# Second norm in token order, expert outputs scattered by the experts, image sum on VectorE, output stage with its identity in PSUM

## What was changed

In stage A the token tiles are made by a matmul of the image with a matrix that subtracts the mean and holds the gate's columns beside it, so the second norm's sum of squares is taken along the free axis; the scale is applied in the routing. The next image's first norm is issued before the routing of the last one, and the token scatter of an image is issued between the patch copies of the next. A token row has a 129th element, its token number. Stage B scatters each slab's output rows to token rows with four indirect DMAs from GpSimd; stage C loads them with plain DMAs. Its image sum moves from an identity matmul with a ScalarE copy to VectorE. In the output stage the bias is one matmul over 512 columns instead of four over 128, the identity that VectorE multiplies stands in PSUM, and the ring of loads has six places. Both slot buffers are set to zero first, from a small tile.

```diff
+            def scatter(i):
                 pool.wait_ge(slots_ready, i + 1)
-                pool.wait_ge(tok_act, LT * i + LT)
-                pool.wait_ge(zeroed, 64)
-                pool.sem_inc(passed, 1)
+                pool.wait_ge(zeroed, 256)
                 for t in range(TILES):
                     nc.gpsimd.indirect_dma_start(
                         xb, bass.IndirectOffsetOnAxis(ap=sidx[:, t:t + 1], axis=0), ht[:, t], None,
                         bounds_check=SLOTS - 1, oob_is_err=False).then_inc(scattered, 16)
-                pool.wait_ge(scattered, 16 * TILES * i + 16 * TILES)
+                pool.wait_ge(scattered, 16 * TILES * (i + 1))
                 pool.sem_inc(ht_free, 1)
+
+            for i in range(B):
+                pool.wait_ge(normed, LT * (i + 1))
+                for a in range(PR):
+                    if a == 2 and i:
+                        scatter(i - 1)
+                    patches(i, a)
+            scatter(B - 1)
...
+            def centre_strips(i):
+                pe.wait_ge(raw_loaded, 16 * (i + 1))
+                if i:
+                    pe.wait_ge(patch_act, NX4 * i)
+                    pe.wait_ge(sum_act, NS * i)
+
+                def var(t):
+                    pe.wait_ge(squared, LT * i + t + 1)
+                    nc.tensor.matmul(pv[0:LT, :], pick[:, t], sq[:, t % 2], start=(t == 0),
+                                     stop=(t == LT - 1)).then_inc(var_ready, 1)
+
+                for t in range(LT):
+                    if t >= 3:
+                        pe.wait_ge(squared, LT * i + t - 2)
+                    nc.tensor.matmul(PM[t % 3][:], centre[:, 0:P], xr[:, strip(t)], start=True,
+                                     stop=True).then_inc(centred, 1)
+                    if t >= 2:
+                        var(t - 2)
+                var(LT - 2)
+                var(LT - 1)
...
+                    centre_strips(i + 1)
+                pe.wait_ge(setup_v, 5)
+                pe.wait_ge(scaled, PR * (i + 1))
+                for q in range(NG):
+                    pe.wait_ge(x1_ready, LT * i + (TG * q + tiles_of(q) - 1) // 4 + 1)
+                    if q >= 3:
+                        pe.wait_ge(tok_act, NG * i + q - 2)
+                        pe.wait_ge(tok_dve, NG * i + q - 2)
+                    for k in range(tiles_of(q)):
+                        t = TG * q + k
+                        mm = nc.tensor.matmul(group(q)[:, k], xs[:, t * P:(t + 1) * P], centre[:], start=True,
+                                              stop=True)
                     mm.then_inc(tok_psum, 1)
-                for t in range(TILES):
-                    mm = nc.tensor.matmul(bank[4][:, t * E0:(t + 1) * E0], xc[:, t * P:(t + 1) * P], gw[:],
-                                          start=True, stop=True)
-                mm.then_inc(logit_psum, 1)
-
-                pe.wait_ge(chosen, i + 1)
-                o2 = ohb[:].rearrange("p t e -> p (t e)")
-                nc.tensor.matmul(bank[5][:, 0:256], upper[:], o2, start=True, stop=True)
-                nc.tensor.matmul(bank[5][:, 256:512], onesb[:], o2, start=True, stop=True).then_inc(rank_psum, 1)
-                pe.wait_ge(tok_act, LT * i + LT)
+                if i + 1 < B:
+                    factor_strips(i + 1)
...
+                    centred_strips(i + 1)
+                act.wait_ge(x1_ready, LT * (i + 1))
+                for q in range(NG):
+                    act.wait_ge(tok_psum, NG * i + q + 1)
+                    n = tiles_of(q)
+                    nc.scalar.activation(ht[:, TG * q:TG * q + n, 0:P], group(q)[:, :, 0:P], ACT.Copy)
+                    if q >= 3:
+                        act.wait_ge(tok_dve, NG * i + q - 2)
+                    nc.scalar.activation(square[:, q % 3, 0:n], group(q)[:, :, 0:P], ACT.Square).then_inc(tok_act, 1)
+                act.wait_ge(tok_dve, NG * (i + 1))
+                nc.scalar.activation(dev[:], se[:], ACT.Sqrt, bias=eps5[:], scale=1.0 / P).then_inc(tok_dev, 1)
+            exp(B - 1)
...
+                link(nc.vector.tensor_tensor(ht[:, :, 0:P], ht[:, :, 0:P], by_token(dev, [P, TILES, P]), ALU.mult))
...
+                    reciprocal(i + 1)
+                for q in range(NG):
+                    c = slice(TG * q, TG * q + tiles_of(q))
+                    dve.wait_ge(tok_act, NG * i + q + 1)
+                    nc.vector.tensor_copy(lg[:, c], group(q)[:, :, P:])
+                    nc.vector.tensor_reduce(se[:, c], square[:, q % 3, 0:tiles_of(q)], AX.X, ALU.add).then_inc(tok_dve, 1)
+                if i + 1 < B:
+                    norm(i + 1)
+                routing(i)
...
-        SLAB_US = 7.0
...
+        SLAB_US = 8.3
...
+            for n in range(SLABS):
+                pool.wait_ge(y_ready, n + 1)
+                pool.wait_ge(homes, n + 1)
+                for k in range(4):
+                    nc.gpsimd.indirect_dma_start(
+                        yb, bass.IndirectOffsetOnAxis(ap=home[:, n % 4, k:k + 1], axis=0), y[:, n % 2, k], None,
+                        bounds_check=M - 1, oob_is_err=False).then_inc(y_stored[n % 2], 16)
...
+                nc.vector.tensor_scalar(home[:, n % 4], tok[:, n % 4, :, P], float(NOWHERE), None, ALU.add
+                                        ).then_inc(homes, 1)
                 dve.wait_ge(down_psum, n + 1)
                 if n >= 2:
-                    dve.wait_ge(y_stored[n % 2], 16 * (n // 2))
+                    dve.wait_ge(y_stored[n % 2], 64 * (n // 2))
...
-RANKED = (10, 16, 19, 25, 28, 34, 37, 43)
...
+RANKED = (10, 13, 16, 20, 23, 26, 30, 33)
...
+            def outputs(i, q):
+                sp.dma_start(yt[:, q * QT:(q + 1) * QT], yb_d[i][:, q * QT:(q + 1) * QT]).then_inc(y_loaded[q], 16)
...
-            def gather(i):
-                if i:
-                    pool.wait_ge(weighted, PAIRS * i)
-                for t in range(TILES):
-                    n = i * TILES + t
-                    nc.gpsimd.indirect_dma_start(yt[:, t], None, yb,
-                                                 bass.IndirectOffsetOnAxis(ap=slots_all[:, n:n + 1], axis=0)
-                                                 ).then_inc(gathered, 16)
...
-                    nc.tensor.matmul(bank[:], ident[:], xs[:, i % 2, strip(c)], start=True, stop=False)
                     for k in range(4):
-                        mm = nc.tensor.matmul(bank[:, k * P:(k + 1) * P], yc[:, 4 * c + k], ident[:], start=False,
-                                              stop=(k == 3))
+                        mm = nc.tensor.transpose(bank[:, k * P:(k + 1) * P], yc[:, 4 * c + k], ident[:])
...
-                        nc.scalar.activation(xs[:, i % 2, strip(c)], bank("misc")[:], ACT.Copy).then_inc(x2_ready, 1)
...
+                        nc.vector.tensor_tensor(xs[:, i % 2, strip(c)], xs[:, i % 2, strip(c)],
+                                                misc[used_misc[0] % 2][:], ALU.add).then_inc(x2_ready, 1)
...
-    RING, DEEP, BANKS, LAG = 5, 3, 4, 2
+    RING, DEEP, BANKS, LAG = 6, 3, 4, 2
...
+                nc.tensor.matmul(acc[r % BANKS][:], bias[:, c], gt[:, n % 2].rearrange("p k j -> p (k j)"),
+                                 start=True, stop=False)
                 for k in range(K1):
                     t = slice(k * P, (k + 1) * P)
                     for e in range(NE):
-                        nc.tensor.matmul(acc[r % BANKS][:, t], ye[:, r % RING, e, t], diag[:, r % DEEP, NE * k + e],
-                                         start=(e == 0), stop=False)
-                    mm = nc.tensor.matmul(acc[r % BANKS][:, t], bias[:, K1 * c + k], gt[:, n % 2], start=False,
-                                          stop=True)
+                        mm = nc.tensor.matmul(acc[r % BANKS][:, t], ye[:, r % RING, e, t],
+                                              diag[:, r % DEEP, NE * k + e], start=False,
+                                              stop=(k == K1 - 1 and e == NE - 1))
...
-                tt(diag[:, r % DEEP], ident[:].unsqueeze(1).broadcast_to(wide),
+                tt(diag[:, r % DEEP], unit[:, 0:P].unsqueeze(1).broadcast_to(wide),
...
-    xb, yb = scratch("xb_dram", (SLOTS, P)), scratch("yb_dram", (SLOTS, P))
+    xb, yb = scratch("xb_dram", (SLOTS, TW)), scratch("yb_dram", (M, P))
```

More of the change, by code:

```diff
@@ L113 @@
 SLOTS = E0 * CAP
[L116 to L201, removed]
@@ L277, in involution_and_routing @@
[L277 to L284, removed]
+        number = T1("number")
+        blanks = sb("blanks", [P, 2 * TW], F32)
+        PM = [bank[0], bank[4], bank[5]]
+        pv = bank[6]
+        raw_loaded, loaded = sem("raw_loaded"), sem("loaded")
@@ new lines, in involution_and_routing @@
+        consts = sem("consts")
+        setup = sem("setup")
+        setup_v = sem("setup_v")
+        bn_chain = sem("bn_chain")
+        zeroed, blank = sem("zeroed"), sem("blank")
+        gate_psum = sem("gate_psum")
+        centred, squared, var_ready = sem("centred"), sem("squared"), sem("var_ready")
```

(159 more changed lines are left out.)

357 lines of the change are left out of this document (171 added, 186 removed).

## The computation

```python
x = x + _L0_conv_ref(_ln_c(x), L0 conv weights)      # 8 x 128 x 64 x 64; norm over 128 channels; 7x7 involution
y = _L0_ffn_ref(_ln_t(_to_tokens(x)), L0 ffn weights)  # top-1 of 8 experts, capacity 5120 tokens each:
    idx = argmax(softmax(h @ gate_w + gate_b)); pos = running count of idx; kept = pos < C
    buf[idx, pos] = h; ybuf = relu(buf @ w1 + b1) @ w2 + b2
    y = nan_to_num(ybuf[idx, pos] * (prb * kept))
x = x + _from_tokens(y)
x = x + relu(conv3x3(_ln_c(x)) + bias)
x = x + _L1_ffn_ref(_ln_t(_to_tokens(x)), edge_index)  # graph attention over 524288 edges picks 2 of 4
                                                       # experts per token, softmax weights, then add
```

## Where the time went without the edit

| what | value |
|---|---|
| time, median of 3 runs | 8548.14 us (8546.86 to 8549.59) |
| the profiled execution | 8545.2 us, its span 8543.5 us |
| PE, DVE, ACT, POOL busy | 7472.0, 5345.7, 2130.7, 4817.4 us |
| convolution matmuls, L1269, 128x512 | 518.3 us busy in 1152 records |
| expert row gathers, L1099 | 256, 1173 ns each |
| token scatter in stage A, one issue (L377) | 0.97 us and 0.30 us idle |
| expert row gather beside the sort (L1099, 2571 to 2607 us) | 1.90 to 2.02 us and 0.30 us idle |
| PE busy from 2800 to 3600 us | 769 of 800 us |

### One profiled run, no edit

The page is one execution under the profiler, slowest core; times in us unless marked ns, Lnnn a source line. Parts: engine busy times, 40 slices in busy tenths (PEclk is TensorE's granted clock), DMA queues, the critical chain, the costliest instruction groups (busy, mean ns, idle before and its releaser), DMA issues. The chain is left out here.

```text
span 8543.5 us, 101615 instructions
## 1 busy us (share of the span) xinstructions
PE 7472.0 (87%) x36259; PEld 5417.0 (63%) x36259; DVE 5345.7 (63%) x7672; ACT 2130.7 (25%) x4133; POOL 4817.4 (56%) x4761
## 2 busy tenths in 40 slices
PE   7888888699947999949999999999999999999477
PEld 5565556466633444427777777777777777777367
DVE  6656555556667344216777677767777777677577
ACT  4444445344421222101112111211121111111000
POOL 2222333200024765757777777777777777777484
PEclk9999999899978999979999999999999999999789
DMA  3100000122211343354111211121121112111256
GB/s 138 40 31 31 31 30 28 39 100 63 66 53 67 79 82 72 45 64 54 40 41 40 49 40 40 42 49 40 41 47 42 40 40 51 40 40 41 71 193 248
DMA packets 403031, 510.07 MB, mean 60 GB/s; under 512 B 241045, under 2 KB 314190, under 8 KB 380370
## 3 DMA queue, kind: packets, MB, share of 16 engines
q1 hardware_dynamic: 223794, 258.39, 11.3%
q0 software_dynamic: 148160, 84.63, 7.4%
q10 hardware_dynamic: 30816, 163.59, 4.8%
HBM read 246.18 MB, written 263.86 MB: 60 GB/s over the span
## 5 line engine op out<-in xcount | busy, mean ns | idle before, releaser
L1826 POOL DMA_INDIRECT e_row<-rows_dram,e_idx x3328 | 3161.9, 950 | 1022.6 <-issue 1012.0
L1721 PE MATMUL e_found<-e_pieces,e_hot 128*128 128x512 f32 x12288 | 3043.6, 400 | 0.0
L1721 PEld LDWEIGHTS e_found<-e_pieces,e_hot 128*128 128x128 f32 x12288 | 2246.0, 188 | 497.9
L1858 DVE TENSOR_TENSOR e_hot<-e_spread,e_lows 128x1024 fp32r<-128x1024 f32 x770 | 935.2, 1214 | 308.4 <-PE e_spread L1707 301.8
L1883 DVE TENSOR_TENSOR e_prod<-e_found,e_pick 128x512 f32<-128x512 f32 x768 | 530.1, 690 | 802.6 <-PE e_found L1721 794.3
L1888 DVE TENSOR_REDUCE e_row<-e_prod 128x16 f32<-128x512 f32 x768 | 785.2, 1022 | 0.0
L1791 ACT ACTIVATE e_ex<-e_dx 128x512 f32<-128x512 f32 x64 | 38.5, 601 | 2934.9 <-DVEq L1919 2934.9
L1734 PE MATMUL e_bank<-e_h,e_w 128*128 128x512 f32 x1024 | 529.0, 642 | 174.9 <-ACT e_hid L1781 174.9
L377 POOL DMA_INDIRECT xb_dram<-a_so,a_sidx x256 | 250.4, 978 | 687.7 <-DVE a_sidx L661 528.7
L1743 PEld LDWEIGHTS e_bank<-e_w,e_hid 128*128 128x128 f32 x4096 | 503.2, 197 | 103.7 <-issue 103.7
L1269 PE MATMUL c_conv<-c_xp,c_w 128*128 128x512 f32 x1152 | 518.3, 604 | 0.0
(11 more groups left out here) (388 smaller groups left out, 11049.1 us busy)
## 6 DMA issues: line engine op xcount, KB each, us to landing
ys_dram<-e_y ACTq DMA_DIRECT2D x64, 1024.0 KB, 4.0
f_ye<-ys_dram SPq DMA_DIRECT2D x64, 1024.0 KB, 5.5
e_row<-rows_dram,e_idx POOLq DMA_INDIRECT x3328
res_dram<-e_st ACTq DMA_DIRECT2D x64, 768.0 KB, 5.5
xb_dram<-a_taps ACTq DMA_DIRECT2D x4, 5120.0 KB, 42.9
b_tok<-xb_dram SPq DMA_DIRECT2D x80, 256.0 KB, 3.0
yb_dram<-b_y ACTq DMA_DIRECT2D x80, 256.0 KB, 3.4
x_dram<-a_xs SPq DMA_DIRECT2D x9, 2048.0 KB, 6.3
```

The source lines that it names most:

```text
L1721: mm = nc.tensor.matmul(found[k % 2][:].rearrange("p s c -> p (s c)"), hot[:, k % 2, g], pieces[:, q, g].rearrange("p s c -> p (s c)"), st ...
L1826: nc.gpsimd.indirect_dma_start(row[:, s, u], None, rows, bass.IndirectOffsetOnAxis(ap=idx[:, s, u:u + 1], axis=0)).then_inc(gath[s], 16)
L1858: nc.vector.tensor_tensor(hot[:, k % 2], spread[:].unsqueeze(1).broadcast_to([P, HG, P]), lows[:].unsqueeze(2).broadcast_to([P, HG, P]), A ...
```

## A guess before measuring

Step order was taken to bound stage A, TensorE stage B and later stage C, GpSimd's gathers the output stage's end. 8548 - 310 + 55 - 70 - 45 - 55 gives about 8123, put at 8135 us for start-up traffic, range 8030 to 8270.

## Measured

The edit saved 3.2% of the run time.

The changed kernel takes 8273.81 us (median of 4 runs, 8268.1 to 8278.4) where the kernel before takes 8547.5 us (4 runs, 8538.15 to 8549.59). The ratio is 0.9682, 95% interval 0.9665 to 0.9698: 274 us faster. The forecast was 8135 us, 8030 to 8270, so the direction held and the size did not.

What follows compares the result with a forecast made beforehand.

Steps and rivals of the forecast that it cites:

- Stage A, forecast 310 us shorter: Stage A, bound by step order: 42 us saved for each of seven images, about 20 for the last, minus 310 us.
- The start: Start of the kernel: start-up traffic of the larger zero fill, 12 us, taking about 8123 to 8135 us.
- The path from one image's sum to the next tap copy: Stage A: centring overlaps the sum, then token groups 12, scaling 7, routing 16; about 50 us in all, from 105.4.
- The scatter between the patch copies: Stage A: 32 token scatter issues of about 1.28 us, 41 us against 27 us of taps, charged 13 us.
- Stage B, forecast 55 longer: Stage B, TensorE-bound: larger sort portions and four scatters make a slab about 9.1 us instead of 8.4, plus 55 us.
- Head of stage C, forecast 70: Stage C before the first convolution: sort steps moved to stage B leave it, minus 70 us.
- Rest of stage C, forecast 45: Stage C afterwards, TensorE-bound: a 512-column identity matmul in each of 64 strips falls away, minus 45 us.
- Output stage, forecast 55: Output stage: gathers from 1.32 us to nearer 1.0, bias matmuls from 103 us to some 35, minus 55 us.
- The rival of the forecast: Stages A and B: slow slab scatters and 40 us patch holds, about 8730 us; chance 0.03 of slower by over 0.2%.

## Afterwards

### Why the prediction had the direction and missed the size

The kernel became 274 us faster, to 8273.8 us, where 8135 us was forecast with 8270 as the upper bound. The gain is stage C's for the most part: it got 179 us shorter, stage A 60, the output stage 58, and stage B 26 longer. The main cause of the miss is stage A, in three terms.

**Stage A, forecast 310 us shorter, measured 60: the step that failed.**

- *The start.* The forecast gave 12 us for the traffic of a larger zero fill. The first image's sum came 117.5 us later than before, at 307.8 us. The main cause is that ScalarE issues sixteen fills of small packets ahead of the first image's work and is held in their issue for 141 us. With the same fills issued by SyncE the kernel took 8143.1 us, 131 us less, and the first sum came at 164.7 us. With the same bytes in six transfers of wide rows the issue took 3.8 us and the kernel 8209.5 us. So it is many small packets on an engine that has other work, and neither the bytes nor the DMA engines' load.
- *The path from one image's sum to the next tap copy.* The forecast had it at about 50 us instead of 105; it measured 60.4. The failed step is that the next image's centring would overlap the sum. TensorE begins it only behind the sum's last matmuls, at 492.2 us in the third image, and VectorE, done with the sum at 494.5, stands 14.1 us until the centring has ended. From ScalarE's first centring copy to the first token group are 15.3 us that the forecast had at nothing. The token groups took 12.1 us, as forecast. Routing and scaling took 17.9 us where 23 was forecast, the scaling product over 4096 elements 4.4 of them. The other 15.1 us, 9.0 from the first sum to the centring and 6.1 of the next norm's product, are what the forecast left unnamed in its 50.
- *The scatter between the patch copies.* The forecast charged 13 us for it: 41 us of issues against 27 us of taps. It cost 22. From the routing's end, 544.8 us in the third image, it was 49.5 us until the patch sums could start, as some issues took up to 1.97 us instead of 0.98 and the landing had to be waited for; the taps were done 30.5 us after the routing. The patch sums overwrite the buffer that the scatter reads, so they cannot start before it ends: ScalarE stood ready at 575.3 and started at 594.3. With a quarter of the scatters issued the period, from one image's sum to the next, fell from 177.1 to 155.2 us and the kernel to 8089.7 us.

Together the last two leave 21.7 us saved per image instead of 42, 152 over seven. The misses are then 105 us at the start (117.5 less the 12 charged) and 142 us in the period (7 x 20.3), about half of that from the path and half from the scatter. That the kernel with the start mended lands 8 us from the forecast is chance: the 142 us are made up by stages B and C, 92 us better than forecast, and by a first sum 37 us earlier than forecast (164.7 us against 190.2 + 12).

**Stage B, forecast 55 longer, measured 26.** The reason given was larger sort portions with four scatters of about 2.2 us beside them. The portions cost 47 us: with the old portion of 7.0 put back, and the scatters kept, stage B took 720 us instead of 767. These 720 are 21 less than before the change, so no net cost of the scatters shows; where the 21 come from was not traced. The scatter's mean was 1.71 us with 0.3 us between, so 8.0 us per slab, which stays below a slab's 9.6 us (767.1 / 80).

**Head of stage C, forecast 70, measured 85, in part for another reason.** With the old portion put back the head was 50 us longer and stage B 47 shorter, and the kernel took 8289.2 us, 15 more (26 by the ratios to the kernel before, run beside each). The moved sort steps are therefore no gain of 70 us at a price of 55 for scatters and steps, but a trade one for one between these two stretches. The other 35 us of the head are not moved sort steps; what they are is not shown.

**Rest of stage C, forecast 45, measured 93: two terms were missed.** TensorE bounds this stretch, as the forecast said, and the identity matmul of the image went with 55.8 us busy there before; no run puts it back alone. The other four matmuls per strip became transposes, which the forecast read as the same work. A float32 transpose of a tile takes 0.13 us where the matmul took 0.25; with matmuls put back the kernel took 8302.2 us, 28 more. The Trainium skill, "TensorE: Matmul & The Clock Gate", in its Terms, has the transpose mode as four times faster for FP32; this case's trace shows a factor of 1.9 per tile, and that decides here. The second missed term is the sort portion: with the old one put back this stretch took 1083.8 us instead of 1054.4, and 1057.6 to 1063.9 in four other runs with the same stage C. So 20 to 29 us of the 93 come with the steps moved into stage B, and they are what the portion gains.

**Output stage, forecast 55, measured 58.** GpSimd's gathers fell from 1.27 to 0.98 us once VectorE's product took one operand from PSUM, and the chain that ends last is no longer GpSimd's (4% of the span before, 1% after). With the operand back in SBUF the gathers took 1.27 us again, the stage 52 us more, and the kernel 8320.3 us, 47 more. The Trainium skill, "SBUF — State Buffer", section "Who interferes with whom", says that VectorE and GpSimd contend only for one shared port pair, and that a VectorE instruction with at most one SBUF input, outside the two-port modes, leaves it free; the trace agrees, 980 against 1272 ns. The bias matmuls fell to 70 us, not to 35, while TensorE waits 50 us for VectorE's product there.

The rival of the forecast had two parts. That slab scatters complete so slowly that each slab waits for its buffer did not come: VectorE's waits for those stores were 9.9 us in all of stage B. They were 72.0 us with the smaller sort portion. That stage A's scatter holds up every patch phase did come, with 19 us of ScalarE's waiting per image instead of the rival's 40.

### What to carry to other kernels

Before a bulk fill is put ahead of an engine's work, count its packets as well as its bytes: issue many small ones from a queue whose engine has nothing else to do, or fill from a wide tile. When a slow step is moved into an overlap, look for the buffer that it reads and ask who must wait to overwrite it; the time of the step counts from when its input is ready, not from where it stands in the program. Before two steps are called overlapped, look at what each engine issues ahead of the second one. And where TensorE bounds a float32 stage, a turn written as a transpose costs about half of the same turn written as a matmul.

### What the runs showed of the hardware that was not expected

Issuing DMAs is not always a half-microsecond affair, as it was for the two key loads (0.39 and 0.45 us): sixteen transfers of packets of about 1 KB (some 37100 packets, 38 MB) held ScalarE for 140.9 us, which is about the time that the data took to move, while the same bytes in six transfers of wide rows were issued in 3.8 us and moved at some 430 GB/s instead of mostly 220 to 380. In stage C a float32 transpose leaves one record and 0.13 us per 128x128 tile, the matmul with the identity two records and 0.25 us. GpSimd's indirect gathers in the output stage took 1272 ns beside a VectorE product of two SBUF tiles and 980 ns when one of the two stood in PSUM, with VectorE's own time unchanged at 2283 ns.
